# First attention on a steady schedule with summed denominators, and a tree of adds in the second attention

### What is the reference?

```python
x = x + _L0_attn_ref(_layernorm(x), Wq, Wk, Wv, Wo)
x = x + _L0_ffn_ref(_layernorm(x), ...)
x = x + _L1_attn_ref(_layernorm(x), weight_qkv, weight_out)
x = x + _L1_ffn_ref(_layernorm(x), ...)

def _L0_attn_ref(x, Wq, Wk, Wv, Wo):          # 8 sequences of 512, 16 heads of 32
    q, k, v = proj(Wq), proj(Wk), proj(Wv)
    scores = jnp.einsum('bhqd,bhkd->bhqk', q, k) * scale
    w = jnp.where(causal, jax.nn.relu(scores + 0.1), 0.0)
    w = w / (jnp.sum(w, axis=-1, keepdims=True) + EPS)
    out = jnp.einsum('bhqk,bhkd->bhqd', w, v)
    return jnp.einsum('btc,oc->bto', out, Wo)

def _L1_attn_ref(x, weight_qkv, weight_out):   # attends over the first axis: sequences of 8
    attn = jnp.einsum('lnhd,mnhd->nhlm', q, k)
    attn = jax.nn.softmax(jnp.where(causal, attn, -inf), axis=-1)
    out = jnp.einsum('nhlm,mnhd->lnhd', attn, v)
    return jnp.einsum('lne,fe->lnf', out, weight_out)
```

### What does the change do?

In the first attention the two extra steps of a batch go: the last two key tiles' values are made in steps 0 and 1 of the next batch, and the fills are laid out anew, with the first output at step 7 and up to two fills in a step. The weights' ring has four places for three. TensorE multiplies by the ones only at a quad's first key tile (its first 128 queries) and at its last (the other 384); in between, DVE adds the weights of the key tiles into `w_sum`. The first batch's x comes as four DMAs, three value projections of the first batch move behind the opening, 1/std is made on GpSimd by `pow` instead of a ScalarE root and a reciprocal, the residual is added in place, and `attn` has two places. In the second attention the average's reduction over `m` becomes a tree of adds; at `m` of 1 the product is the result. The core of the diff:

```diff
@@ -79,16 +79,16 @@
...
+        W_RING = 4
...
+        w = sb("a_w", [P, W_RING, 4, SEQ])
+
+        w_sum = sb("a_w_sum", [P, 4, SEQ - P])
...
-        TURN = [("q", 1), ("k", 1), ("o", 0), ("o", 1), ("q", 2), ("k", 2), ("o", 2), ("o", 3), ("q", 3), ("k", 3),
-                ("x", 0), ("x", 1), ("x", 2), ("x", 3), ("q", 0), ("k", 0), ("v", 0), ("v", 1), ("v", 2), ("v", 3)]
...
+
+        AT_STEP = [[("v", 1)], [("q", 1)], [("k", 1)], [("v", 2)], [("v", 3)], [("q", 2)], [("k", 2)], [("o", 0)],
+                   [("o", 1)], [("o", 2)], [("q", 3)], [("k", 3)], [("x", 1)], [("x", 3)], [("k", 0)], [("v", 0)]]
+        LATE = {9: ("o", 3), 11: ("x", 0), 12: ("x", 2), 13: ("q", 0)}
+        TURN = [what for s in range(STEPS) for what in AT_STEP[s] + ([LATE[s]] if s in LATE else [])]
+        OPENING = [("x", 0), ("x", 1), ("x", 2), ("x", 3), ("q", 0), ("k", 0), ("v", 0)]
...
-        AT_STEP = [[n] for n in range(16)] + [[16, 17], [18, 19]]
...
+            for i in range(ST):
+                sp.dma_start(xt[:, i, :], by_tile[:, i, :]).then_inc(x_first[i], 16)
...
+
+            def root(b):
+                pool.wait_ge(var_ready, b + 1)
+                nc.gpsimd.tensor_tensor(rstd[:], mean_var[:, :, 1], minus_half[:], ALU.pow).then_inc(rstd_ready, 1)
...
             def values(s, b):
                 quad, kc = divmod(s, ST)
-                pe.wait_ge(w_masked, b * N_STEP + s + 1)
...
-                              w[:, s % 3, r, P * kc:SEQ], start=(kc == 0), stop=(kc == ST - 1), skip_group_check=True)
+                    ins = pe.matmul(num[32 * r:32 * r + 32, P * kc:SEQ], v[:, kc, HD * h:HD * (h + 1)],
+                                    w[:, s % W_RING, r, P * kc:SEQ], start=(kc == 0), stop=(kc == ST - 1),
+                                    skip_group_check=True)
+                if kc == ST - 1:
+                    pe.wait_ge(w_summed, (b * QUADS + quad + 1) * (ST - 1))
                 for r in range(4):
-                    ins = pe.matmul(den[32 * r:32 * r + 32, P * kc:SEQ], ones[:, 0:HD],
-                                    w[:, s % 3, r, P * kc:SEQ], start=(kc == 0), stop=(kc == ST - 1),
-                                    skip_group_check=True)
+                    if kc == 0:
+                        ins = pe.matmul(den[32 * r:32 * r + 32, 0:P], ones[:, 0:HD], w[:, s % W_RING, r, 0:P],
+                                        start=True, stop=True, skip_group_check=True)
+                    elif kc == ST - 1:
+                        ins = pe.matmul(den[32 * r:32 * r + 32, P:SEQ], ones[:, 0:HD], w_sum[:, r, :],
+                                        start=True, stop=True, skip_group_check=True)
                 ins.then_inc(pv_done, 1)
 
             def batch(b, last):
-                for s in range(N_STEP + 2):
-                    if s < N_STEP:
...
+                for s in range(STEPS):
+                    scores(s, b)
+                    side(b, last, s, False)
                     if s >= 2:
-                        if s == 2:
-
-                            n = len(OPENING) if isinstance(b, int) and b == 0 else None
-                            for k in range(2):
-                                pe.wait_ge(pj_taken[k], n // 2 if n else b * (PER_TURN // 2) + 3)
                         values(s - 2, b)
-
-            for n, what in enumerate(OPENING):
+                    elif not first(b):
...
+            def weights(s, b):
+
+                kc = s % ST
+                if not (first(b) and s < W_RING):
+                    act.wait_ge(pv_done, b * STEPS + s - W_RING + 1)
+
+                    act.wait_ge(w_summed, (b * QUADS + s // ST - 1) * (ST - 1) + max(kc, 1))
+                act.wait_ge(sc_full, b * STEPS + s + 1)
+                for r in range(4):
+                    nc.scalar.activation(w[:, s % W_RING, r, P * kc:SEQ], sc[:, r, P * kc:SEQ], ACT.Relu,
+                                         bias=shift[:], scale=ATTN_SCALE).then_inc(sc_taken, 1)
...
             def batch(b, last):
...
+                for s in range(STEPS):
+                    if s == 2 and not first(b):
+                        take_numerator(QUADS - 1, b - 1)
+                    elif s >= 6 and s % ST == 2:
+                        take_numerator(s // ST - 1, b)
+                    weights(s, b)
+                    for late in (False, True):
+                        for what in made(b, last, s, late):
+                            take(what, use(b, what), None if first(b) and what == ("v", 2) else b)
...
+            def sum_weights(s, b):
+
+                quad, kc = divmod(s, ST)
+                n = (b * QUADS + quad) * (ST - 1) + kc - 1
+                dve.wait_ge(w_masked, b * STEPS + s + 1)
+                at = slice(P * (kc - 1), SEQ - P)
+                if kc == 1:
+                    if not (first(b) and quad == 0):
+
+                        dve.wait_ge(pv_done, b * STEPS + ST * quad)
+                    before = w[:, (s - 1) % W_RING, :, P:SEQ]
+                else:
+                    dve.wait_ge(w_summed, n)
+                    before = w_sum[:, :, at]
+                dve.tensor_tensor(w_sum[:, :, at], before, w[:, s % W_RING, :, P * kc:SEQ], ALU.add)\
+                    .then_inc(w_summed, 1)
+
+            def take_denominator(quad, b):
+                dve.wait_ge(pv_done, b * STEPS + ST * (quad + 1))
                 dve.tensor_scalar(sums[:], den[:], ATTN_EPS, None, ALU.add).then_inc(den_taken, 1)
-                dve.wait_ge(den_taken, b * QUADS + quad + 1)
-                steps.mark(dve.reciprocal(sums[:], sums[:]))
-                steps.wait()
-                dve.wait_ge(num_taken, b * QUADS + quad + 1)
-                dve.tensor_tensor(attn[:], attn[:], sums[:], ALU.mult).then_inc(attn_ready, 1)
+
+            def divide(quad, b):
+                n = b * QUADS + quad
+                dve.wait_ge(den_taken, n + 1)
+                dve.reciprocal(sums[:], sums[:]).then_inc(inverse_ready, 1)
+                dve.wait_ge(inverse_ready, n + 1)
+                dve.wait_ge(num_taken, n + 1)
+                dve.tensor_tensor(attn[:, quad % 2, :], attn[:, quad % 2, :], sums[:], ALU.mult).then_inc(attn_ready, 1)
 
             def attn_low(quad, b):
                 dve.wait_ge(at_high, b * QUADS + quad + 1)
-                dve.tensor_tensor(at_l[:, quad, :], attn[:], at_h[:, quad, :].bitcast(F32), ALU.subtract)\
+                dve.tensor_tensor(at_l[:, quad, :], attn[:, quad % 2, :], at_h[:, quad, :].bitcast(F32), ALU.subtract)\
                     .then_inc(at_ready, 1)
 
-
-            STEPS = 2 + QUADS
-
             def batch(b, last):
...
+                for s in range(STEPS):
+                    before = (QUADS - 1, b - 1) if s == 2 else (s // ST - 1, b)
+                    divided = s % ST == 2 and not (s == 2 and first(b))
+                    if divided:
+                        take_denominator(*before)
+                    if s >= 2 and s % ST != 1:
+                        sum_weights(s - 1, b)
+                    elif s == 0 and not first(b):
+                        sum_weights(STEPS - 1, b - 1)
+                    if divided:
+                        divide(*before)
+                    for late in (False, True):
...
@@ -1489,14 +1566,25 @@
                 steps.wait()
                 dve.wait_ge(qkv_ready, n * 3 + 3)
                 vs = v[:, bass.ds(side * POS, m), :].rearrange("p m (h d) -> p m h d", h=HEADS)
-                steps.mark(dve.tensor_tensor(prod[:, 0:m, :].rearrange("p m (h d) -> p m h d", h=HEADS), vs,
-                                             e[:, 0:m, :].unsqueeze(3).broadcast_to([P, m, HEADS, HD]), ALU.mult))
-                steps.wait()
-                dve.tensor_reduce(ao[:, l % Q_RING, :], prod[:, 0:m, :].rearrange("p m c -> p c m"), AX.X, ALU.add)\
-                    .then_inc(ao_ready, 1)
+                weights = e[:, 0:m, :].unsqueeze(3).broadcast_to([P, m, HEADS, HD])
+                if m == 1:
+                    dve.tensor_tensor(ao[:, l % Q_RING:l % Q_RING + 1, :].rearrange("p m (h d) -> p m h d", h=HEADS),
+                                      vs, weights, ALU.mult).then_inc(ao_ready, 1)
+                    return
+                steps.mark(dve.tensor_tensor(prod[:, 0:m, :].rearrange("p m (h d) -> p m h d", h=HEADS), vs, weights,
+                                             ALU.mult))
+                steps.wait()
+
+                while m > 2:
+                    half = m // 2
+                    steps.mark(dve.tensor_tensor(prod[:, 0:half, :], prod[:, 0:half, :], prod[:, m - half:m, :], ALU.add))
+                    steps.wait()
+                    m -= half
+                dve.tensor_tensor(ao[:, l % Q_RING, :], prod[:, 0, :], prod[:, 1, :], ALU.add).then_inc(ao_ready, 1)
 
             PER_COMBINE = 3
-            PER_TURN = POS * 10
+
+            PER_TURN = POS * (PER_COMBINE + 6) + sum((m - 1).bit_length() for m in range(1, POS + 1))
 
...
```

(214 more changed lines are left out.)

161 lines of the change are left out of this document (56 added, 105 removed).

### Where does the old version spend its time?

One profiled execution on the slowest core, in us unless ns is written; L12 is line 12 of the kernel. 1 busy time (PEld: TensorE's weight loads), 2 busy tenths in 40 slices (PEclk: granted clock), 3 DMA queues, 4 the chain that ended last, 5 costly groups with the idle time before them and its releaser, 6 DMA issues. The chain is left out here.

```text
span 3048.7 us, 36653 instructions
## 1 busy us (share of the span) xinstructions
PE 2625.2 (86%) x11665; PEld 1461.2 (48%) x11666; DVE 1359.8 (45%) x2738; ACT 722.7 (24%) x1420; POOL 846.9 (28%) x1222
## 2 busy tenths in 40 slices
PE   7999999996699999599999799998949997488886
PEld 4556556563345544244444344443424443365654
DVE  4344443433132223022222599999876665122221
ACT  4444444442111111011111221121212221011110
POOL 1111111111011212233332342232004777444443
PEclk9999999998799999799999899998969778799998
DMA  2000000002601000322222211010032111399996
GB/s 97 1 28 28 28 28 28 11 4 90 233 14 28 14 28 0 138 90 93 90 90 83 85 50 35 21 41 14 1 83 71 62 60 45 96 247 259 262 251 167
DMA packets 116769, 235.55 MB, mean 77 GB/s; under 512 B 25952, under 2 KB 35296, under 8 KB 116704
## 3 DMA queue, kind: packets, MB, share of 16 engines
q10 hardware_dynamic: 34368, 89.67, 9.5%
q0 software_dynamic: 32640, 62.60, 8.6%
q1 hardware_dynamic: 49696, 82.45, 8.2%
HBM read 167.62 MB, written 67.03 MB: 77 GB/s over the span
## 5 line engine op out<-in xcount | busy, mean ns | idle before, releaser
L1313 PE MATMUL d_qkv_p<-w_p,d_xnT 128*128 128x512 f32 x768 | 346.7, 596 | 3.2 <-ACT d_xnT L1372 3.2
L1085 PE MATMUL c_up<-w,c_xgT 128*128 x576 | 273.6, 598 | 1.6 <-ACT c_xgT L1111 1.6
L378 ACT ACTIVATE a_w<-a_sc,a_shift 128x256 f32<-128x256 f32 (+3 forms) x512 | 229.0, 533 | 183.4 <-PE a_sc L280 183.4
L720 PE MATMUL b_up<-b_xnT,w_p 128*128 128x512 f32 x512 | 241.0, 634 | 25.1 <-DVE b_hT L931 25.1
L1313 PEld LDWEIGHTS d_qkv_p<-w_p,d_xnT 128*128 128x128 f32 x768 | 142.1, 191 | 160.6 <-issue 157.0
L1709 POOL DMA_INDIRECT table<-e_token_now,e_slot_now x192 | 194.3, 1012 | 60.0 <-issue 60.0
L213 POOL TENSOR_TENSOR a_carrier<-a_eps 128x1 f32<-128x1 f32 x128 | 26.2, 205 | 616.6 <-ACT a_w L378 616.6
L1330 PE MATMUL d_op<-d_wo,d_aoT 128*128 128x512 f32 x256 | 135.3, 678 | 66.1 <-ACT d_aoT L1390 66.0
L720 PEld LDWEIGHTS b_up<-b_xnT,w_p 128*128 128x128 f32 x512 | 104.2, 206 | 155.7 <-issue 129.8
L1085 PEld LDWEIGHTS c_up<-w,c_xgT 128*128 128x128 f32 x576 | 105.0, 192 | 107.3 <-issue 107.3
L1068 PE MATMUL c_yp<-w,c_hT 128*128 x288 | 137.5, 600 | 8.3 <-DMA w<-in_w_down_dram 7.4
(11 more groups left out here) (282 smaller groups left out, 4841.1 us busy)
## 6 DMA issues: line engine op xcount, KB each, us to landing
wg_ring<-in_w_gate_dram ACTq DMA_DIRECT2D x60, 384.0 KB, 4.8
wu_ring<-in_w_up_dram ACTq DMA_DIRECT2D x60, 384.0 KB, 6.0
wd_ring<-in_w_down_dram ACTq DMA_DIRECT2D x60, 384.0 KB, 7.1
expert_rows<-c_y ACTq DMA_DIRECT2D x72, 256.0 KB, 2.0
a_xt<-in_x_dram SPq DMA_DIRECT2D x8, 1024.0 KB, 5.3
x<-a_yt SPq DMA_DIRECT2D x8, 1024.0 KB, 4.3
X<-x SPq DMA_DIRECT2D x8, 1024.0 KB, 14.3
rows<-b_xn SPq DMA_DIRECT2D x8, 1024.0 KB, 5.8
```

Source lines behind the costliest of these rows:

```text
L378: nc.scalar.activation(w[:, s % 3, r, P * kc:SEQ], sc[:, r, P * kc:SEQ], ACT.Relu, bias=shift[:], scale=ATTN_SCALE).then_inc(sc_taken, 1)
L720: ins = pe.matmul(up[:, 2 * (f % 2) + k, :], w[:, c, P * f:P * (f + 1)], xnT[:, c, :], start=(c == 0), stop=(c == CC - 1))
L1085: ins = pe.matmul(up[:, p, :], xgT[:, p, P * c:P * (c + 1)], w13[:, bass.ds(e * CC + c, 1), :].rearrange("p a f -> p (a f)"), start=(c == ...
L1313: ins = pe.matmul(qkv_p[:, j, :], xnT[:, l % 2, P * c:P * (c + 1)], w_p[:, c, C * j:C * (j + 1)], start=(c == 0), stop=(c == CC - 1))
```

### How fast was the old version?

| | before |
|---|---|
| median of 3 runs | 3047.22 us (3045.03 to 3052.18) |
| profiled execution, own time | 3050.29 us |
| its span | 3048.7 us |
| mean granted TensorE clock | 0.924 |

### What happened to the run time?

| | before | changed |
|---|---|---|
| median | 3046.12 us (4 runs, 3043.78 to 3052.18) | 2942.94 us (4 runs, 2938.97 to 2950.36) |
| profiled execution, own time / span | 3050.29 / 3048.7 us | 2950.36 / 2948.7 us |
| mean granted TensorE clock | 0.924 | 0.930 |

A forecast was written before the change was run, and what follows sets the result against it. TensorE was taken to bound the first attention, with DVE and TensorE both near full in the second. The first attention's 80 us and the second's 42 us came off: 3047 - 80 - 42 = 2925 us, 8 times in 10 between 2895 and 2968.

The forecast's parts named there:

- the ones' products removed there: First attention: the ones' products 512 and 256 wide go, 53.5 us busy, about 45 us since neighbours overlap.
- DVE's busy share in the middle of the stage: First attention: DVE gains 118 us of adds, lifting it from about 45% to some 75% of the stage, mostly off the path.
- The wait for a batch's outputs: First attention: outputs no longer come while the last quad is still being divided, so the wait of 27.6 us goes.
- some 13 us of slow clock behind it: First attention: slow TensorE clock behind the wait for the outputs goes, about 13 us, an estimate.
- a shorter opening: Start of the first attention: the shorter opening gives some 3 us.
- New waits: First attention: 8 us charged for new waits, as DVE gets more work.
- the sum of the first attention: First attention: all its gains less the charge for new waits, 80 us.
- The second attention gains 42 us of the 54 us that DVE loses: Second attention: trees of adds take 54 us off DVE over four chunks; TensorE sets part of the pace, so 42 us count.
- The way to a slower kernel: First attention: each of 32 quads makes TensorE wait for DVE's sums, 198 us lost, about 3114 us; chance of slower 0.03.

### Why the kernel became faster, and why by less than forecast

The forecast was 2925 us, 122 us less; the kernel takes 2942.94 us, 103 us less. Three things made it faster, and each was priced by a run of its own or by the traces: TensorE no longer multiplies the ones at every key tile of the first attention (41 us by the end of that stage), the new schedule lets a batch's outputs find their operands ready (25 us), and DVE's averages in the second attention are trees of adds in place of reductions (40.5 us). The first two figures come from a kernel with the new schedule and the old products, and the first holds more than the products, as points 1 and 2 say.

1. *TensorE bounds the first attention, so the ones' products removed there count in full; DVE's adds count for little.* Right, but that the size came out near is in part luck. The products removed were put at 45 us by their spacing. With the products put back and the adds taken out, the stage ended 41.4 us later, and a batch took 85.1 us in place of 79.4 us. In those 41.4 us are about 13 us of slow clock that the kernel with the old products had (point 2), and against them stands about as much that the changed kernel lost at the scores (point 3). With the adds shrunk to one column the stage ended 3.1 us earlier and a batch took 78.9 us, though 103 us of DVE work were gone; two kernels with the same first attention ended it 2.4 us apart, so the adds cost a few us. DVE's busy share in the middle of the stage went from 31.9 to 52.1 us of 80, 65% where 75% was forecast; the forecast's own terms (118 us more on 45% of some 745 us, in a stage 80 us shorter) give 68%.

2. *The wait for a batch's outputs, 27.6 us, and some 13 us of slow clock behind it go.* Right for the whole change: in the changed trace that wait is 0.0 us in the loop, the same output projections take 135.7 us in place of 147.4 us, and TensorE's granted clock in the middle of the stage is 1.00 (0.98 before). Wrong for the schedule alone: this and a shorter opening were put at 43.6 us, and the schedule with the old products brought 24.7 us. There the slow clock had moved and not gone: TensorE waited 2.2 us ahead of a batch's first query projection, and behind that the clock fell to 0.50 in six of seven batches. The projections of queries, keys and values took 481.0 us, against 467.9 us before and 468.1 us in the changed kernel, where this wait is 1.8 us and the clock stayed up. So the gain that the forecast put down to the schedule came in part only with the sums on DVE.

3. *New waits cost 8 us.* This is the term that was mis-sized, and with it the sum of the first attention (80 us forecast, 66.1 us measured to its last store): the new costs were about 21 us. A batch has 16 steps. In steps 12 and 13 the fills are now short transposes, so TensorE outruns ScalarE, which works there without a gap (6.3 us in the batch read). This shows in two places. The batch's next query projection needs the last transposed tile, and ScalarE wrote that tile behind four activations of the scores, 2.04 us: the wait ahead of that projection, 4.3 us before, was 12.4 us. With that one order turned round it fell to 3.1 us and the stage ended 8.5 us earlier. And the passes of the scores' products are drawn out, above all those 384 wide: the four products of a pass run partly at once, but in step 13 each waits for another of ScalarE's four activations of the step before. Before and after, for the first of their three passes (a product takes 438 ns as before, a pass longer):

```profile
L280 PE MATMUL a_sc<-a_q_h,a_k_h 32*128 32x384 f32 x128 | 14.3, 438 | 8.3 <-ACT a_w L378 8.3
```

```profile
L322 PE MATMUL a_sc<-a_q_h,a_k_h 32*128 32x384 f32 x128 | 21.9, 438 | 2.5 <-ACT a_w L409 0.6
```

Over all widths the scores, as many and as wide as before, keep TensorE busy for 158.4 us in place of 138.7 us: 19.7 us, of which 12.1 us are in the 384 wide. TensorE's idle time up to the last store, without the waits for the outputs, hardly changed, 47.3 us before and 48.3 us after, because old waits ahead of the scores went as new ones came. So the new costs were 1.0 + 19.7 = 20.7 us, mostly in drawn-out passes and not in waits. The swap of ScalarE's order left it there (158.4 us); what else would remove it was not tried.

4. *The opening brings 3 us.* It brought nothing net. The first scores come at 35.5 us in place of 43.2 us, but three value projections of about 2.8 us each were moved out of the opening into the first batch.

5. *The sum of the first attention.* With 45 us for the products (an estimate from their spacing; no run shows them alone), the wait of 27.6 us, 11.7 us of clock, nothing for the opening and 20.7 us of new costs it would be about 64 us, and 66.1 us were measured. So the missing 14 us are the opening's 3 us and the scores and waits beyond the 8 us charged.

6. *The second attention gains 42 us of the 54 us that DVE loses, since TensorE then sets part of the pace.* Right, though the 42 us were a judgement and not worked out: 53.6 us of DVE work went and the stage lost 40.5 us; with the reduction put back it took 580.6 us, as before. DVE was put at 123 us a chunk beside TensorE's 120 us; the trace has 114 and 120 us busy. The 13 us between are idle time of DVE, 70.0 us before and 82.7 us after: the largest new parts are the wait for the exponentials, which ScalarE makes behind TensorE's projections (21.5 us before, 27.7 us after), and a single wait of 2.7 us. TensorE in turn waits 38.3 us for DVE's averages, turned and copied, in place of 66.0 us. The Trainium skill, in "VectorE: DVE Perf Modes", section "The perf-mode tier table", gives 2293 ns for an fp32 add of 2048 elements in SBUF; the trace agrees, with 2292 ns.

7. *The way to a slower kernel: each quad makes TensorE wait for the sums.* It did not happen. TensorE waited for the sums once, 3.1 us, at the end of the last batch, where no other work stands between the last sum and its product.

### What carries over to other kernels?

Where TensorE is full and DVE is not, a product by ones that only adds up tiles can be done as adds on DVE, one product at the end; price it by the spacing of the matmuls removed, not by their busy time (45 us and 53.5 us here; 41.4 us came out, with other effects in it). When a schedule takes a wait away, look for the steps whose fills became short: the next engine in the chain (here ScalarE) sets the pace there, and its order of work decides, which one swap of two operations showed. Look for it in busy time too: the same scores took 19.7 us more, and no wait says so. A slow clock behind a wait can move to the next wait; compare the same products' time in all variants. When DVE and TensorE are both near full, count only part of what one loses: here 40.5 us of 53.6 us.

### What was not expected of the hardware?

A reduction over `m` rows of 512 elements, read across the rows, costs DVE 1912 ns at 3 rows and 3717 ns at 4, so 1.24 and 1.81 ns an element, and 1.76 ns at 8 (7190 ns); the reduction of 2048 elements that lie side by side (the one of the scores, to 64 sums) took 2286 ns, 1.12 ns an element. After the step between 3 and 4 rows the trees gain most: by these times 0.5 us at 3 rows, 1.8 us at 4 and 3.0 us at 8. Why the step is there, no run shows.

GpSimd's one-column add, issued once a step, became slower because DVE had more adds to do: a mean of 205 ns before, 323 ns in the changed kernel with the longest at 993 ns, and 199 ns again with DVE's adds shrunk to a column. Half of them still take 193 ns; the mean is raised by some that take much longer. The two groups, changed kernel and shrunk adds:

```profile
L252 POOL TENSOR_TENSOR a_carrier<-a_shift 128x1 f32<-128x1 f32 x128 | 41.3, 323 | 518.8 <-ACT a_w L409 518.8
```

```profile
L253 POOL TENSOR_TENSOR a_carrier<-a_shift 128x1 f32<-128x1 f32 x128 | 25.5, 199 | 534.7 <-ACT a_w L410 534.7
```

The Trainium skill, in "SBUF — State Buffer", section "SBUF: two separate sides", says that a DVE operation with two SBUF inputs and a GpSimd operation that reads SBUF exclude each other for a whole instruction; the means agree with that. DVE's 128 x 512 product of the division went from 692 to a mean of 750 ns, and is 692 ns again with the adds shrunk.
